# Weight matrices stored in memory as 128-row pieces, the shared expert's first matrix in four transfers, and ScalarE's order in the first stage

### Which function is being tuned?

```
x = tokens                                                 # 2048 x 1024 on each core, f32
x = x + 0.5 * ffn(layernorm(x))                            # first stage
x = x + attn_block(layernorm(x))                           # Q, K, V, attention, Wo, FFN of 4096
x = x + 0.5 * ffn(layernorm(x))
ffn(u)  = square(relu(u @ Ws1)) @ Ws2 + routed             # Ws1 1024x512, Ws2 512x1024
routed  = experts weighted by trunc(softmax of top 2)      # zero unless a weight is exactly 1
attn    = softmax((q k' - dist_scale |t-u|, masked) / 8) v @ Wo + bo
attn_block(u): x = layernorm(u + attn(u)); y = relu(x @ W1 + b1) @ W2 + b2; layernorm(y + x)
```

### Which lines change?

Each weight matrix is laid out ahead of the launch so that a piece (1024 rows by 512 columns) is one block of 128 partitions by 4096 elements: what one partition receives lies together, 16 KB, where before it was eight rows of 2 KB (for Ws2, four of 4 KB). Ws1 is laid out by its four column blocks and loaded in four transfers, each with its own semaphore. In ScalarE's program of the first stage the norm of the z tile of a step is moved ahead of the first eviction of V of that step.

```diff
-def piece(w, r, c):
-    return w[1024 * r:1024 * r + 1024, 512 * c:512 * c + 512].rearrange("(c p) f -> p c f", p=128)
...
-        self.Wv_d = din("Wv", [D, D])
+        self.Wv_d = din("Wv", [2, 128, 4096])
...
-        self.W1a_d = din("W1a", [D, FF])
-        self.W2a_d = din("W2a", [FF, D])
+        self.W1a_d = din("W1a", [8, 128, 4096])
+        self.W2a_d = din("W2a", [2, 4, 128, 4096])
...
-        self.Ws1_d = din("Ws1", [D, FE])
-        self.Ws2_d = din("Ws2", [FE, D])
+        self.Ws1_d = din("Ws1", [128, 4096])
+        self.Ws2_d = din("Ws2", [128, 4096])
...
@@ tensor_first
-            w.wait_ge(S.d_ws1, 16)
+            w.wait_ge(S.d_ws1[fc], 16)
             w.wait_ge(S.relu, j - 1)
             w.wait_ge(S.xn1, 4 * b + 4)
             for dc in range(NDC):
-                m = te.matmul(K.bank(j % 2), K.ws1[:, dc, 128 * fc:128 * fc + 128], K.xnT1(dc, 512 * b, 512),
+                m = te.matmul(K.bank(j % 2), K.ws1(fc, dc), K.xnT1(dc, 512 * b, 512),
@@ scalar_first
-        if on(VAL):
-            v_out(k - VAL, 0)
         if on(ROW2 + 1):
             i = k - ROW2 - 1
             normed("z", i, K.mv2[:, 2 * i:2 * i + 2], K.rs2[:, i:i + 1], K.nm2[:, i:i + 1])
+        if on(VAL):
+            v_out(k - VAL, 0)
         if on(VAL) and k - VAL < LATE:
             v_out(k - VAL, 1)
@@ pool_first
-    po.dma_start(K.ws1, K.Ws1_d.rearrange("(c p) f -> p c f", p=128)).then_inc(S.d_ws1, 16)
+    for fc in range(4):
+        po.dma_start(K.VV[:, 16896 + 1024 * fc:17920 + 1024 * fc], K.Ws1_d[:, 1024 * fc:1024 * fc + 1024]
+                     ).then_inc(S.d_ws1[fc], 16)
     w.wait_ge(S.d_x[3], 16)
-    po.dma_start(K.ws2, K.Ws2_d.rearrange("(c p) f -> p c f", p=128)).then_inc(S.d_ws2, 16)
+    po.dma_start(K.VV[:, 20992:25088], K.Ws2_d).then_inc(S.d_ws2, 16)
...
     for k in range(2):
-        po.dma_start(as8(K.slot(k)), piece(K.Wv_d, 0, k)).then_inc(S.d_wv, 16)
+        po.dma_start(K.slot(k), K.Wv_d[k]).then_inc(S.d_wv, 16)
...
@@ pool_main (and so for Wo, W2, Ws1, Ws2)
-            dst, src = as8(K.wcW1[name[1]]), piece(K.W1a_d, 0, name[1])
+            dst, src = K.wcW1[name[1]], K.W1a_d[name[1]]
```

More of the change, by code:

```diff
@@ L75, in __init__ @@
         many = lambda name, n: [one("%s%d" % (name, k)) for k in range(n)]
-        self.d_id, self.d_wr, self.d_ws1, self.d_ws2 = one("d_id"), one("d_wr"), one("d_ws1"), one("d_ws2")
+        self.d_id, self.d_wr, self.d_ws1, self.d_ws2 = one("d_id"), one("d_wr"), many("d_ws1", 4), one("d_ws2")
         self.d_sel, self.d_cols = one("d_sel"), one("d_cols")
@@ L152, in __init__ @@
         self.x0_d = din("x0", [T, D])
-        self.Wq_d = din("Wq", [D, D])
-        self.Wk_d = din("Wk", [D, D])
-        self.Wv_d = din("Wv", [D, D])
-        self.Wo_d = din("Wo", [D, D])
+        self.Wq_d = din("Wq", [2, 128, 4096])
+        self.Wk_d = din("Wk", [2, 128, 4096])
+        self.Wv_d = din("Wv", [2, 128, 4096])
+        self.Wo_d = din("Wo", [2, 128, 4096])
         self.cols_d = din("cols", [128, 56])
         self.ds_d = din("dsc0", [1, 1])
-        self.W1a_d = din("W1a", [D, FF])
-        self.W2a_d = din("W2a", [FF, D])
+        self.W1a_d = din("W1a", [8, 128, 4096])
+        self.W2a_d = din("W2a", [2, 4, 128, 4096])
         self.rows_d = din("rows", [6, D])
-        self.Ws1_d = din("Ws1", [D, FE])
-        self.Ws2_d = din("Ws2", [FE, D])
+        self.Ws1_d = din("Ws1", [128, 4096])
+        self.Ws2_d = din("Ws2", [128, 4096])
         self.W1e_d = din("W1e", [NE, D, FE])
@@ L231, in __init__ @@
         self.rp1 = r[:, 464:480]
-        self.ws1 = as8(self.VV[:, 16896:20992])
         self.ws2 = self.VV[:, 20992:25088].rearrange("p (c f) -> p c f", c=4)
@@ L255, in slot, with s1_tile, ws1 @@
         return self.RG[:, 4096 * (k % 4):4096 * (k % 4 + 1)]
+    @staticmethod
+    def s1_tile(w, fc, dc):
+        return w[:, 1024 * fc + 128 * dc:1024 * fc + 128 * dc + 128]
+    def ws1(self, fc, dc):
+        return self.s1_tile(self.VV[:, 16896:20992], fc, dc)
     def xnT1(self, dc, lo, n):
@@ L1310, in tensor_main @@
             c, nn = 512 * dc + 128 * lo, 128 * (hi - lo)
-            m = te.matmul(K.bank(P.bank_of[key])[:, 0:nn], as8(K.slot(kk))[:, dc, 128 * fc:128 * fc + 128],
+            m = te.matmul(K.bank(P.bank_of[key])[:, 0:nn], K.s1_tile(K.slot(kk), fc, dc),
                           K.xn3t(b)[:, c:c + nn], start=dc == 0, stop=dc == 7, skip_group_check=True)
@@ L2216, in pool_first @@
                 w.wait_ge(S.d_sp[i % 8], 32)
-            po.dma_start(as8(K.slot(2)), piece(K.Wk_d, 0, 0)).then_inc(S.d_wk0, 16)
+            po.dma_start(K.slot(2), K.Wk_d[0]).then_inc(S.d_wk0, 16)
         if k == ROW2 + 16:
@@ L2222, in pool_first @@
             w.wait_ge(S.turned2, 16)
-            po.dma_start(as8(K.slot(3)), piece(K.Wq_d, 0, 0)).then_inc(S.d_wq0, 16)
+            po.dma_start(K.slot(3), K.Wq_d[0]).then_inc(S.d_wq0, 16)
             for i in (12, 13):
@@ L2226, in pool_first @@
                 w.wait_ge(S.d_sp[i % 8], 32)
-            po.dma_start(as8(K.HT[:, :]), piece(K.Wk_d, 0, 1)).then_inc(S.d_wk1, 16)
+            po.dma_start(K.HT[:, :], K.Wk_d[1]).then_inc(S.d_wk1, 16)
 def pool_general(K, S, G, po, w, again):
@@ L2260, in pool_main @@
     w.wait_ge(S.v_mm, NV)
-    po.dma_start(as8(K.slot(4)), piece(K.Wq_d, 0, 1)).then_inc(S.d_wq1, 16)
+    po.dma_start(K.slot(4), K.Wq_d[1]).then_inc(S.d_wq1, 16)
     for i, name in enumerate(P.copies()):
         if name[0] == "wo":
-            dst, src = as8(K.wcWo[name[1]]), piece(K.Wo_d, 0, name[1])
+            dst, src = K.wcWo[name[1]], K.Wo_d[name[1]]
         elif name[0] == "w1":
-            dst, src = as8(K.wcW1[name[1]]), piece(K.W1a_d, 0, name[1])
+            dst, src = K.wcW1[name[1]], K.W1a_d[name[1]]
         elif name[0] == "w2":
-            dst, src = as8(K.wcW2[name[1], name[2]]), piece(K.W2a_d, name[2], name[1])
+            dst, src = K.wcW2[name[1], name[2]], K.W2a_d[name[1], name[2]]
         elif name[0] == "s1":
-            dst, src = as8(K.wcS1), K.Ws1_d.rearrange("(c p) f -> p c f", p=128)
+            dst, src = K.wcS1, K.Ws1_d
         else:
-            dst, src = K.wcS2.rearrange("p (c f) -> p c f", c=4), K.Ws2_d.rearrange("(c p) f -> p c f", p=128)
+            dst, src = K.wcS2, K.Ws2_d
         w.wait_ge(S.d_wc[i % 2], 16 * (i // 2))
@@ L2289, in settled_first @@
     w.wait_ge(S.bq, 1)
-    for s in (S.d_id, S.d_wr, S.d_ws1, S.d_ws2, S.d_sel, S.d_rowc, S.d_gc, S.d_gb, S.d_wk0, S.d_wk1, S.d_wq0, *S.d_x):
+    for s in (S.d_id, S.d_wr, *S.d_ws1, S.d_ws2, S.d_sel, S.d_rowc, S.d_gc, S.d_gb, S.d_wk0, S.d_wk1, S.d_wq0, *S.d_x):
         w.wait_ge(s, 16)
@@ L2421, with pieces @@
                      r("L0_attn_ln2_g"), r("L0_attn_ln2_b")], axis=0)
+    def pieces(w):
+        a = w.reshape(-1, 8, 128, w.shape[1] // 512, 512)
+        return np.ascontiguousarray(a.transpose(0, 3, 2, 1, 4)).reshape(a.shape[0], a.shape[3], 128, 4096)
     cols = np.concatenate([r("L0_attn_" + k).reshape(-1, 128).T for k in ("bq", "bk", "b1", "bv")], axis=1)
     shared = {
-        "Wq": r("L0_attn_Wq"), "Wk": r("L0_attn_Wk"), "Wv": r("L0_attn_Wv"), "Wo": r("L0_attn_Wo"),
+        **{k: pieces(r("L0_attn_" + k))[0] for k in ("Wq", "Wk", "Wv", "Wo")},
         "cols": np.ascontiguousarray(cols),
         "dsc0": r("L0_attn_dist_scale").reshape(1, 1),
-        "W1a": r("L0_attn_W1"), "W2a": r("L0_attn_W2"),
+        "W1a": pieces(r("L0_attn_W1"))[0],
+        "W2a": np.ascontiguousarray(pieces(r("L0_attn_W2")).transpose(1, 0, 2, 3)),
         "rows": np.ascontiguousarray(rows),
-        "Ws1": r("L0_ffn_Ws1"), "Ws2": r("L0_ffn_Ws2"),
+        "Ws1": np.ascontiguousarray(r("L0_ffn_Ws1").reshape(8, 128, 4, 128).transpose(1, 2, 0, 3)).reshape(128, 4096),
+        "Ws2": np.ascontiguousarray(r("L0_ffn_Ws2").reshape(4, 128, 1024).transpose(1, 0, 2)).reshape(128, 4096),
         "W1e": r("L0_ffn_W1"), "W2e": r("L0_ffn_W2"),
```

### What does the profiler show before the change?

How to read it: one execution, slowest core, us unless ns; L and a number is a source line. 1 busy time by engine, 2 the same in 40 slices (tenths; PEclk the granted TensorE clock), 3 DMA queues, 4 the chain that set the end, 5 groups by cost and what they waited for, 6 DMA issues and landing times.

```text
span 1270.4 us, 26954 instructions; the slowest of 8 cores (1249.6 to 1270.4 us)
## 1 busy us (share of the span) xinstructions
PE 1163.3 (92%) x10196; PEld 588.6 (46%) x10196; DVE 817.8 (64%) x1194; ACT 722.9 (57%) x758; POOL 28.4 (2%) x66
## 2 busy tenths in 40 slices
PE   1899779999997899999899999999999988999996
PEld 1445334444443564444355444446544433745454
DVE  5786515566565965658896555889656688725284
ACT  3664437766674676665487576458667643522332
POOL 1000010000000000000000000000000000000000
PEclk9999989999997999999999999999999998999998
DMA  9942469999999833222743233473223177945404
GB/s 207 244 163 84 100 101 120 111 111 162 137 134 194 187 109 103 98 95 94 244 130 131 79 105 109 130 231 118 105 72 133 67 220 269 333 157 199 166 18 152
DMA packets 67767, 181.78 MB, mean 143 GB/s; under 512 B 5150, under 2 KB 43044, under 8 KB 57512
## 3 DMA queue, kind: packets, MB, share of 16 engines
q1 hardware_dynamic: 39208, 150.47, 35.9%
q0 software_dynamic: 28416, 29.41, 20.2%
HBM read 178.86 MB, written 51.38 MB: 181 GB/s over the span
## 4 chain that ended last, share of the span: by engine, by line
PE 71%; DMA 10%; DVE 8%; issue 5%; ACT 4%; SPq 1%; DVEq 0%; ACTq 0%; POOL 0%; POOLq 0%
PE PS L1297 14%; PE PS L1281 14%; PE PS L1183 10%; PE PS L1225 9%; PE PS L1205 8%; PE PS L1261 4%; PE PS L1025 3%; DMA VV<-Ws 2%; DMA Y<-x1sp 2%; PE PS L1338 2%; DMA out<-KT 2%; PE PS L1058 2%; DVE EB L1597 2%; PE PS L1079 1%; DMA RG<-wcWo 1%
## 5 line engine op out<-in xcount | busy, mean ns | idle before, releaser
L1917 ACT ACTIVATE VV<-PS 128x2048 bf16<-128x2048 f32 x128 | 240.3, 1877 | 120.9 <-PE PS L1183 119.7
L1917 ACT ACTIVATE EB<-PS 128x2048 bf16<-128x2048 f32 x128 | 240.3, 1877 | 117.7 <-PE PS L1183 116.3
L1297 PE MATMUL PS<-RG,H 128*128 128x512 bf16 x1024 | 247.9, 380 | 0.0
L1281 PE MATMUL PS<-HT,RG 128*128 128x512 bf16 (+1 forms) x1216 | 234.7, 329 | 1.5 <-DVE H L1654 0.7
L1597 DVE TENSOR_TENSOR VV<-VV,DP 128x2048 bf16<-128x2048 bf16 x128 | 156.3, 1222 | 97.7 <-ACT VV L1917 97.2
L1597 DVE TENSOR_TENSOR EB<-EB,DP 128x2048 bf16<-128x2048 bf16 x128 | 156.2, 1220 | 43.8 <-ACT EB L1917 43.4
L1183 PE MATMUL PS<-QP,KT 64*128 64x512 bf16 x1024 | 157.1, 384 | 10.5 <-ACT VV L1917 5.0
L1281 PEld LDWEIGHTS PS<-HT,RG 128*128 128x128 bf16 x1216 | 105.5, 98 | 91.1 <-issue 38.6
L1297 PEld LDWEIGHTS PS<-RG,H 128*128 128x128 bf16 x1024 | 89.0, 98 | 114.9 <-issue 30.9
L1205 PEld LDWEIGHTS PS<-VV 128*128 128x128 bf16 x2048 | 79.5, 98 | 32.1 <-issue 9.8
L1205 PEld LDWEIGHTS PS<-VV,EB 128*128 128x128 bf16 x2048 | 77.7, 97 | 34.4 <-issue 13.9
(11 more groups left out here) (194 smaller groups left out, 1217.2 us busy)
## 6 DMA issues: line engine op xcount, KB each, us to landing
RG<-wcW SPq DMA_DIRECT2D x61, 1024.0 KB, 5.9
wcW<-W1a POOLq DMA_DIRECT2D x8, 1024.0 KB, 23.8
wcW<-W2a POOLq DMA_DIRECT2D x8, 1024.0 KB, 21.5
RG<-wcWo SPq DMA_DIRECT2D x6, 1024.0 KB, 11.6
Y<-x1sp SPq DMA_DIRECT2D x12, 512.0 KB, 8.7
XT<-x1sp SPq DMA_DIRECT2D x12, 512.0 KB, 6.5
KT<-zsp SPq DMA_DIRECT2D x12, 512.0 KB, 7.7
out<-KT SPq DMA_DIRECT2D x12, 512.0 KB, 3.4
```

Of the source, the lines that this page charges most:

```text
L1281: m = te.matmul(K.bank(P.bank_of[key])[:, 0:nn], as8(K.slot(kk))[:, dc, 128 * fc:128 * fc + 128], K.HT[:, 512 * dc + lo:512 * dc + lo + nn ...
L1297: m = te.matmul(K.bank(P.bank_of[key]), K.H1[:, 512 * g + 128 * tt:512 * g + 128 * tt + 128], as8(K.slot(kk))[:, g % 8, :], start=g == 0, ...
L1917: sc.activation(K.eb(k), K.PS[:, 0:2048], AF.Exp, bias=-12.0, scale=1.0).then_inc(S.exp, 1)
```

### How long did it take before?

| | |
|---|---|
| time of the kernel, median of 3 | 1264.4 us (1263.77 to 1274.86) |
| profiled execution: its time | 1272.0 us |
| profiled execution: span of the slowest core | 1270.4 us (eight cores: 1249.6 to 1270.4) |
| PE (TensorE) busy | 1163.3 us, 92% |
| DVE (VectorE) busy | 817.8 us, 64% |
| ACT (ScalarE) busy | 722.9 us, 57% |
| GpSimd's DMA queue q0 | 28416 packets, 29.41 MB written, 20.2% of 16 DMA engines |
| SyncE's DMA queue q1 | 39208 packets, 150.47 MB, 35.9% |

### What was predicted before the run?

Behind the first stage TensorE was taken to bound the kernel. Start 6, faster loads 1, tail 7, copies 1 make 15 us, less 1 us swallowed: 1264.4 - 14 = 1250.4 us, 8 times in 10 between 1240 and 1261.

### What happened to the run time?

The edit cost 3.0% of the run time.

The kernel became slower: 1306.3 us median against 1265.5 us (5 executions each), ratio 1.030 with a 95% interval of 1.027 to 1.033. The medians hold a few disturbed executions; the ratio leaves them out. The profiled execution took 1306.3 us, the span of its slowest core is 1304.6 us (eight cores: 1285.8 to 1304.6 us). All eight cores lost time.

The account below looks back on a forecast made before the run.

Parts of the forecast that it names:

- the copies: Main stage: copies of weights run beside TensorE work and should return 1 us or nothing; counted as 1 us.
- this rival: First stage: weights' larger packets delay the loads of x, and the tail's gain is lost waiting for the next stage's weights; 1266 us.
- The start: First stage: with Ws1 in four transfers its first quarter lands early and the first Ws1 product starts sooner; 6 us.
- faster loads: First stage: larger descriptors lower GpSimd's queue's 20.2% of the DMA engines, so x comes a little sooner; perhaps 1 us.
- The tail: End of first stage, no x left: norm ahead of eviction opens the ring of 5.44 us steps; four steps save 7 us.

### Why was the prediction wrong?

I forecast a gain of 14 us, to 1250.4 us, between 1240 and 1261 us; the kernel took 1306 us, 3.0% more than before. The main cause is that the copies of weights from memory to memory, in the main stage, went in far longer DMA packets and held up the small loads and stores of SyncE's queue.

**The step that failed is the copies.** I wrote that the copies of weights in the main stage "run beside TensorE work and should return 1 us or nothing". They cost about 46 us. Both ends of such a copy lie in memory, and with a piece as one block it goes in long packets: 3.1 us and 21.5 KB each on average in the window 286 to 384 us, against 0.15 us and 1.0 KB. In that window SyncE's queue moved 1.55 MB instead of 5.48 MB. The Wo piece, a plain load of 1 MB, took 103 us to land instead of 14 us, and TensorE, which takes its products in a planned order, stood for 36.1 us. Short stops with nothing shown that it waited for, 8.5 us in 200 to 350 us against 2.5 us before, came on top; their cause stays open. With all 20 copies made of short rows again and the rest of the change kept, the kernel took 1256.7 us, ratio 0.9935; 1.030 / 0.9935 is 3.7%, 46 us. With the layout of 18 copies as the only change the kernel before became 2.5% slower. With the copies made by rows of 8 KB (1.02 us a packet) and all else as changed, the kernel stood in between, at ratio 1.0144. Three lengths, three losses in the same order: 0.15, 1.02 and 3.1 us a packet give 0, 26 and 46 us over the kernel with short copies. From rows of 8 KB to whole blocks the copies moved nearly the same bytes in that window (9.75 and 9.96 MB), so those 20 us go with the packets' length. For the first 26 us a part of the copies' greater rate (8.60 to 9.75 MB) isn't excluded.

The bytes of the copies were the same in all, and their own landing got faster (W1's median 23.8 to 19.1 us). I looked at a queue's share of the engines, 20.2%, averaged over the whole span. In the copies' stretch it was over 80%, and there the other queue's work lives in the gaps: what counts is how long one packet holds the engine, not what the queue uses in all. The Trainium skill has this in "DMA: Bandwidth & Descriptors", section "Queues, rings and completion order": each DMA engine goes round the queues that have work, and changes over only at a packet's end. The traces agree: while GpSimd's 463 packets passed, SyncE's queue got 623, instead of 3000, and beside 1334 packets of the 8 KB copies it got 1381, so 1.3 and 1.0 to one. That the profile counts as a packet what that page calls one, no run here shows. I had this rival in hand for the first stage ("the larger packets of the weights take turns from the loads of x") and priced it at 1266 us, but never applied it where GpSimd's queue is busiest.

**The start, 6 us from Ws1 in four transfers and 1 us more from faster loads: wrong.** In the whole change the first Ws1 product started at 31.90 us instead of 31.44 us on the profiled cores, and as the mean of the eight cores at 31.4 to 32.0 us in the four kernels with all the new loads, against 28.9 to 30.2 us in the three with the old ones. TensorE's wait of 6.4 us for Ws1 did vanish; a wait of 4.5 us for a turned tile of x took its place, since VectorE waited 17.0 us instead of 10.6 us for x. The DMA engines were full (share 0.93 to 1.04 from 10 to 40 us), so weights that come sooner make x come later. With Ws1 alone in four transfers, beside ScalarE's new order, the product started 1.6 us earlier than without, mean of the eight cores. With longer rows for Ws2 and Wv as well it started 3.9 us later than that. So the faster loads, priced at a gain of 1 us, cost more than the four transfers gave.

**The tail, 7 us: right in its mechanism, too small.** Here ScalarE's norm of the next tile was put ahead of its eviction of V. With that as the only change the kernel took 1255.5 us, ratio 0.9925, 9.5 us less. The steps between the last evictions went from 5.44, 5.44 and 6.95 us to 3.90, 3.71 and 2.17 us. I had the steps at 3 to 4.1 us, but the last, 6.95 us long, I priced like the ones ahead of it: it alone gave 4.8 us instead of 2.4. Some 1.5 us of this (6.95 - 5.44) is TensorE's clock, which the forecast left out. In the kernel before, TensorE idled 3.10 us ahead of the last two turns, and from 158 to 160 us its granted clock was at 0.50 (1.2 GHz) instead of 1.00. The last turn took 1.01 us, where the one ahead of it had taken 0.61 us, and the product behind it was slower too:

```profile
152.55 0.61 PE PS L1049 x8
...
157.99 1.01 PE PS L1049 x8
```

The clock reached 0.50 in this tail on all eight cores of the kernel before. In the whole change, and with ScalarE's order alone, it stayed at 1.00 on all eight from 140 us to the end of the last V product.

So the change holds a gain of about 8 us and a loss of about 46 us. The gain is 9.5 us of ScalarE's order, less what the later start gives back. The main cause of the outcome is the packets' length in the copies to scratch.

### What carries over to other kernels?

Ahead of making a transfer's rows longer, ask which other queue is at work on the same DMA engines and whether something small on it is awaited: a long packet is time that every packet of the other queue waits. Judge it in the stretch where both queues run, by time a packet (share x engines x window / packets), not by the share over the span. A small store of 128 short rows was hit about as hard as a 1 MB load of 128 long ones (69 to 101 us against 103 us to land). That fits the same number of turns for both, which wasn't tried by itself.

### What did the runs show of the hardware?

- A copy between two places in memory whose both sides lie together goes in far longer packets than rows of a tile: 21.5 KB on average, very short packets included, against 7.3 KB with padded rows and 1.0 KB with rows of 512 elements.
- Longer packets didn't move more in all. In 286 to 384 us the core moved 145, 132 and 118 GB/s with packets of 0.15, 1.02 and 3.1 us, with the engines near full each time. The copies themselves moved 8.60, 9.75 and 9.96 MB, SyncE's queue 5.48, 3.10 and 1.55 MB.
- The DMA engines' share was near full in the good and in the bad kernel alike, so the 40 slices of the page can't show this loss. The landing times do: 12 to 14 us against 69 to 101 us for the stores of Q.
